# A sparse graph layer with its row search and its gathers in two phases, put into sixteen windows

## The chip, the cores and the metric

The kernel runs on all 8 cores of one Trainium2 chip; every core computes 1,024 rows of the output from inputs of its own, with no exchange between cores. The metric is the device time of the slowest core in microseconds. A core has TensorE (PE), VectorE (DVE), ScalarE (ACT), GpSimd (POOL) and SyncE (SP, which here only issues DMAs), each with an instruction stream of its own that runs in order; semaphores tie them together. 16 DMA engines move the data.

## The reference

```python
a_hat = adjacency + jnp.eye(adjacency.shape[0], dtype=adjacency.dtype)
dinv = jnp.sum(a_hat, axis=1) ** (-0.5)
a_norm = dinv[:, None] * a_hat * dinv[None, :]
support = x @ W.T + b
y = a_norm @ support                  # x: 8192 x 128, adjacency: 8192 x 8192
return _layernorm(x + y, axis=-1)     # over the 128 features, eps 1e-5
```

All is float32. Off the diagonal an entry of the adjacency is nonzero with chance 1/4096, and the diagonal is nonzero. A core with 1,024 rows of the output needs of the 7,168 other nodes j only those with a nonzero in one of its rows: the marked ones, 1,531 to 1,636 of them on a core with the inputs of the seed (1,599 on core 7). For each it needs the sum of the whole row j (8,192 entries, for dinv), x of j, and column j of its own rows.

## The kernel before, in words

The host gives each core `table` (for each other node j a line with the core's 1,024 own entries of column j and the 128 of x; a last line of zeros), `rest` (the other nodes' full rows, each in four pieces of 2,048), its own square block `own_cols` and its own x.

*Phase one, find.* 28 batches of B = 2 tiles of 128 lines come from `table` (columns only) through `c_ring`, 4 batches deep. ScalarE sums absolute values of each line (L418), a nonzero marks it. VectorE adds the batch to `own_sum` (L474, for the degrees of the core's own rows) and makes `marks` and `skip` (L478, L480) and running counts (L486); TensorE turns them into ranks with two bf16 matmuls of two columns (L657, L659); VectorE adds `skip` (L465). GpSimd then scatters, tile by tile, each marked line's number to place rank of a list in DRAM (L333, 56 indirect DMAs). Unmarked lines fall out of bounds. An early part of the list is read back after 16 tiles, so that three groups can be gathered before the whole list is there. After the loads of the four own batches SyncE reads the whole list back; VectorE and TensorE turn it into offsets.

*Phase two, groups.* For each 128 marked nodes GpSimd gathers the lines of `table` into `t_ring` (L342) and the four pieces of the rows into `a_ring` (L353; 12 places). VectorE sums the first 960 entries of each piece (L572) and ScalarE the other 1,088 (L432). TensorE makes the group's support from x (transpose L706, ScalarE's copy L439, matmul L710), VectorE adds the bias (L576) and the parts (deg, L589), GpSimd raises deg to -0.5 (L396), VectorE scales the support (L593), and TensorE adds the eight tiles columns x support into `ps_out` (L699). A 128x128 float32 matmul is two records in the trace. `groups` nests one `If` for each group, so that only as many run as the list has; group 0 comes last and closes the accumulation.

*Own block.* Its support (L675, L426, L683, L542), its degrees (L689, L382), `base`, which is the own x and support with the scales that let the output be normalised without a division (L557 to L567), the matmuls of base (L719) and the 64 tiles of the own block (L699, 128 records) run in the hole between the phases and at the start of phase two, while gathers are under way. At the end each pair of output tiles goes through statistics, GpSimd's root and the normalisation, and is stored.

## Time and profile before

| | us |
|---|---|
| timed runs, median (lowest to highest of 3) | 359.41 (358.48 to 361.07) |
| profiled execution, slowest core (7), span | 358.1 |
| spans of the other cores | 341.5 to 357.2 |
| busy in the span: PE, DVE, ACT, POOL | 97.6, 175.4, 156.0, 187.0 |
| moved by DMA | 96.15 MB, 268 GB/s on average |

The span goes from the first to the last instruction of a core. Core 2, with 1,531 marked nodes, has 12 groups to gather instead of 13. No engine is busy for much over half of the span.

### The profile page before, as it was taken

To read this page: it belongs to the slowest core of one execution; us is meant where nothing else is said; L and a number is where in the kernel's file an instruction comes from. 1 tells how busy PE (TensorE), PEld (TensorE's weight loads), DVE (VectorE), ACT (ScalarE), POOL (GpSimd) and SP (SyncE) were. 2 spreads that over 40 slices of the span, in tenths; PEclk is the share of its full clock that TensorE was granted. 3 is DMA by queue.
4 is the path that set the end of the run, shared out by engine and by line. 5 is a ranking of instruction groups with operands and counts; after the bars stand their busy time and mean duration, and the time that the engine had idled before them with its cause. 6 is when DMAs were issued, how large, how long until landed. Compare 5 with 4: busy or idle time off the path is not lost.

```text
span 358.1 us, 2865 instructions; the slowest of 8 cores (341.5 to 358.1 us)
## 1 busy us (share of the span) xinstructions
PE 97.6 (27%) x493; PEld 82.4 (23%) x493; DVE 175.4 (49%) x312; ACT 156.0 (44%) x255; POOL 187.0 (52%) x161
## 2 busy tenths in 40 slices
PE   0010110010110630015974325124043152351640
PEld 0000000000000630004964314224043042241420
DVE  0998879879789400127324343334343433434360
ACT  0899857657550100022424644254354442543620
POOL 9759896069888877781605534433434445200030
PEclk9999999999999999999995555565665555555685
DMA  6999999999999000599999999999999999996201
GB/s 156 322 279 306 319 297 323 326 320 321 311 312 292 10 2 2 151 303 327 323 335 332 337 332 337 338 319 342 327 336 339 329 334 338 309 331 259 105 14 46
DMA packets 22471, 96.15 MB, mean 268 GB/s; under 512 B 3773, under 2 KB 6077, under 8 KB 15933
## 3 DMA queue, kind: packets, MB, share of 16 engines
q0 software_dynamic: 11184, 60.22, 50.9%
q1 hardware_dynamic: 11260, 35.65, 31.9%
q14 instruction: 21, 0.17, 0.1%
q8 instruction: 6, 0.10, 0.1%
HBM read 96.89 MB, written 1.44 MB: 275 GB/s over the span
## 4 chain that ended last, share of the span: by engine, by line
DMA 59%; issue 15%; DVE 8%; PE 6%; ACT 6%; POOL 3%; SPq 1%; POOLq 1%; DVEq 0%; ACTq 0%
DMA a_ring<-rest,rest_at 37%; DMA c_ring<-table 16%; DMA own_block<-own_cols 6%; PE ps_out L699 5%; ACT ps_out L418 4%; DVE own_sum L474 3%; DVE parts L572 2%; POOL a_ring L353 2%; ACT a_ring L423 2%; PE ps_out L719 1%; SPq L270 1%; POOL own_dinv L382 0%; DVE base L567 0%; DVE own_sum L534 0%; DVE stats L610 0%
## 5 line engine op out<-in xcount | busy, mean ns | idle before, releaser
L333 POOL DMA_INDIRECT row_list<-own_support,rank_at x56 | 94.5, 1688 | 26.6 <-issue 13.5
L572 DVE TENSOR_REDUCE parts<-a_ring 128x1 f32<-128x960 f32 x52 | 59.4, 1151 | 73.0 <-DMA a_ring<-rest,rest_at 61.3
L353 POOL DMA_INDIRECT a_ring<-rest,rest_at x44 | 43.8, 995 | 85.1 <-ACT a_ring L432 71.4
L432 ACT ACTIVATE a_ring<-a_ring 128x1088 f32<-128x1088 f32 x52 | 57.6, 1108 | 32.0 <-DMA a_ring<-rest,rest_at 31.6
L699 PE MATMUL ps_out<-support,t_ring 128*128 128x128 f32 x192 | 43.0, 415 | 91.2 <-DVE support L593 91.2
L418 ACT ACTIVATE ps_out<-c_ring 128x1024 f32<-128x1024 f32 x55 | 55.9, 1016 | 24.5 <-DMA c_ring<-table 23.4
L474 DVE TENSOR_TENSOR own_sum<-own_sum,c_ring 128x2048 f32<-128x2048 f32 x27 | 61.9, 2293 | 9.3 <-DMA c_ring<-table 9.0
L699 PEld LDWEIGHTS ps_out<-support,t_ring 128*128 128x128 f32 x192 | 40.2, 318 | 93.7 <-issue 93.7
L432 ACT ACT_TABLE_LOAD x13 | 16.7, 1283 | 47.1 <-DMA a_ring<-rest,rest_at 35.1
L657 PE MATMUL ps_rank<-marks,before 128*128 128x2 bf16 x28 | 4.6, 163 | 92.7 <-DVE marks L478 92.7
L439 ACT COPY x_t<-ps_turn 128x128 f32<-128x128 f32 x13 | 3.5, 265 | 58.2 <-issue 33.0
L657 PEld LDWEIGHTS ps_rank<-marks,before 128*128 128x128 bf16 x28 | 2.9, 104 | 94.3 <-issue 94.3
L396 POOL TENSOR_TENSOR dinv<-deg,neg_half 128x1 f32<-128x1 f32 x12 | 6.9, 574 | 21.8 <-DVE deg L589 21.6
L593 DVE TENSOR_SCALAR support<-support,dinv 128x128 f32<-128x128 f32 x12 | 3.4, 286 | 25.6 <-POOL dinv L396 25.6
L699 PE MATMUL ps_out<-own_support,own_block 128*128 128x128 f32 x128 | 14.5, 276 | 0.0
L699 PEld LDWEIGHTS ps_out<-own_support,own_block 128*128 128x128 f32 x128 | 14.4, 192 | 0.1
L542 DVE TENSOR_TENSOR own_support<-ps_sup,bias 128x512 f32<-128x512 f32 x1 | 0.7, 691 | 24.6 <-DMA row_list<-own_support,rank_at 24.6
L471 DVE COPY own_sum<-c_ring 128x2048 f32<-128x2048 f32 x1 | 7.2, 7162 | 9.7 <-DMA c_ring<-table 9.7
L342 POOL DMA_INDIRECT t_ring<-table,table_at x10 | 10.4, 1036 | 1.8 <-issue 1.8
L423 ACT CAST a_ring<-zero 128x2048 f32<-128x2048 bf16 x6 | 11.3, 1880 | 0.0
L710 PE MATMUL ps_sup<-w_t_sb,x_t 128*128 128x128 f32 x26 | 8.4, 420 | 8.5 <-ACT x_t L439 7.3
L318 POOL MEMSET a_ring<- 128x2048 f32 x6 | 10.5, 1795 | 0.0
(87 smaller groups left out, 155.7 us busy)
## 6 DMA issues: line engine op xcount, KB each, us to landing
c_ring<-table SPq DMA_DIRECT2D x28, 1024.0 KB
own_block<-own_cols SPq DMA_DIRECT2D x4, 1024.0 KB, 20.0
row_list<-own_support,rank_at POOLq DMA_INDIRECT x56
a_ring<-rest,rest_at POOLq DMA_INDIRECT x44, 26.7
base<-x_own SPq DMA_DIRECT2D x1, 512.0 KB, 21.3
out<-base SPq DMA_DIRECT2D x4, 128.0 KB, 1.9
row_list<-t_ring SPq DMA_DIRECT2D x1, 448.0 KB
t_ring<-row_list SPq DMA_DIRECT2D x1, 448.0 KB
```

The source lines that it names most:

```text
L318: nc.gpsimd.memset(a_ring[:, k], 0.0).then_inc(ring_zeroed, 1)
L333: nc.gpsimd.indirect_dma_start(out=row_list, out_offset=bass.IndirectOffsetOnAxis(ap=rank_at[:, k:k + 1], axis=0), in_=row_entry[:, k], in ...
L342: nc.gpsimd.indirect_dma_start(out=t_row(g), out_offset=None, in_=table, in_offset=bass.IndirectOffsetOnAxis(ap=table_at[:, g:g + 1], axis=0),
L353: nc.gpsimd.indirect_dma_start(out=a_part(g, h), out_offset=None, in_=rest, in_offset=bass.IndirectOffsetOnAxis(ap=rest_at[:, h, g:g + 1], ...
L418: nc.scalar.activation(unused(k), c_ring[:, (k // B) % CRING, k % B], ACT.Abs, accum_out=col_abs[:, k:k + 1]).then_inc(found, 1)
L423: nc.scalar.copy(a_ring[:, k // B - 1], zero[:].to_broadcast([P, HALF])).then_inc(ring_zeroed, 1)
L432: nc.scalar.activation(share, share, ACT.Copy, accum_out=parts[:, g, H + h:H + h + 1]).then_inc(done, 1)
L474: nc.vector.tensor_tensor(own_sum[:], own_sum[:], tiles, ALU.add).then_inc(own_added, 1)
L572: nc.vector.tensor_reduce(parts[:, g, h:h + 1], a_part(g, h)[:, 0:V_COLS], AX_X, ALU.add).then_inc(done, 1)
L657: nc.tensor.matmul(ps_rank[b % 2][:, 0:B], before[:], marks[:, tiles], start=True, stop=False)
L699: done = nc.tensor.matmul(own_rows(r), columns[:, r * P:(r + 1) * P], s, start=False, stop=False)
L710: nc.tensor.matmul(ps_sup[:, 0:F], x_t[:], w_t[:], start=True, stop=True).then_inc(sup_done, 1)
```

## The change

The 7,168 other nodes are taken in W = 16 windows of 448 (4 tiles t of 112 partitions; partition p holds nodes 4p to 4p+3 of the window). A window is found, listed, gathered, summed and multiplied by itself, and the gathers of window w run while window w+1 is found (LAG = 2: window w-2 is summed and multiplied in the pass of window w).

- No list in DRAM and no scatter. The ranks of the marked nodes within a window come from four bf16 matmuls; from them VectorE makes for each of the four tiles a matrix of zeros and ones (node by slot, `onehot`), and TensorE multiplies it with the row numbers (`row_no`), which gives the row number of each of the CAP = 128 slots (`row_at`). Numbers are kept less NONE = 16384, so that an empty slot ends at REST: the zero line for the columns, out of bounds for the row pieces.
- For every window 128 lines of `own_t` (columns, 4 KB) are gathered again, and four pieces of the rows; x now lies behind the first piece. `a_ring` has 9 places, so the second to fourth piece of window w wait until the first to third of window w-2 are summed.
- Column blocks are loaded in halves of a window, `c_ring` holds 3 windows. The own block's loads are issued in windows 4 to 7, its support is made in window 8 (`OWN_AT`). VectorE adds columns in steps of 1,024 instead of 2,048; the own block's adds (`own_sums`), degrees, `base` and the 64 tiles of matmuls come behind the loop over windows.
- Windows 14 and 15 are summed and multiplied behind that.
- Marked nodes over 128 in a window would go through `over_list` and `over_group`, which gather them in groups of 128 behind the loop, under an `If`; with the inputs of the seed a window has 77 to 128 of them, so none runs.

In the diff, empty lines are left out.

```diff
+KP = 112
+T = 4
+WROWS = KP * T
+W = REST // WROWS
+TILES = W * T
+CAP = P
+LAG = 2
+C_WINDOWS = 3
+T_RING = 4
+S_RING = 2 * T
...
+            def load(w):
+                if w >= C_WINDOWS:
+                    sp.wait_ge(found, (w - C_WINDOWS + 1) * T)
+                    sp.wait_ge(own_added, (w - C_WINDOWS + 1) * T)
+                rows = own_t[w * WROWS:(w + 1) * WROWS].rearrange("(p t) i -> p t i", t=T)
+                for u in range(2):
+                    at = (w % C_WINDOWS) * T + 2 * u
+                    sp.dma_start(c_ring[0:KP, at:at + 2], rows[:, 2 * u:2 * u + 2])\
...
+            for w in range(W):
+                load(w)
+                if w == C_WINDOWS:
+                    sp.dma_start(w_t[:], w_t_in).then_inc(const_in, 16)
+                    sp.dma_start(bias[:], b_in.to_broadcast([P, F])).then_inc(const_in, 16)
+                    sp.dma_start(base[:], x_own.rearrange("(r p) f -> p r f", p=P)).then_inc(base_in, 16)
+                k = w - C_WINDOWS - 1
+                if 0 <= k < OWN_LOADS:
+                    n = OT // OWN_LOADS
+                    sp.dma_start(own_block[:, k * n:(k + 1) * n],
+                                 own_cols[k * n * P:(k + 1) * n * P].rearrange("(k p) i -> p k i", p=P))\
+                      .then_inc(own_in[k], 16)
...
+            def gather(w):
+                pool.wait_ge(at_ready, w + 1)
+                if w >= T_RING:
+                    pool.wait_ge(multiplied, w - T_RING + 1)
                 nc.gpsimd.indirect_dma_start(
+                    out=t_rows(w), out_offset=None, in_=own_t,
+                    in_offset=bass.IndirectOffsetOnAxis(ap=row_at[:, w:w + 1], axis=0),
+                    bounds_check=last_t, oob_is_err=False).then_inc(t_in[w % T_RING], 16)
...
+                for h in range(H):
+                    k = w * H + h - A_RING
+                    if k >= 0:
+
+                        pool.wait_ge(v_summed, k + 1)
+                        pool.wait_ge(a_summed, k + 1)
+                        if k % H == 0:
+                            pool.wait_ge(x_turned, k // H + 1)
...
+            pool.wait_ge(ring_zeroed, A_RING)
+            for w in range(W):
+                gather(w)
+                if w >= LAG:
+                    root(w - LAG)
...
+            for w in range(W):
+                find(w)
+                if w == OWN_AT:
+                    for n in range(2):
+                        act.wait_ge(own_turned, n + 1)
+                        nc.scalar.copy(own_x_t[:, n * BANK:(n + 1) * BANK], ps_sup[:]).then_inc(own_copied, 1)
+                if w >= LAG:
+                    sum_rows(w - LAG)
+            for w in range(W - LAG, W):
+                sum_rows(w)
...
+            def pick(w):
+                cols = slice(w * T, (w + 1) * T)
+                dve.wait_ge(found, (w + 1) * T)
+                nc.vector.tensor_scalar(marks[0:KP, cols], col_abs[0:KP, cols], 0.0, 1.0, ALU.not_equal, ALU.mult)\
                   .then_inc(mark_ready, 1)
+                nc.vector.tensor_scalar(skip[0:KP, cols], col_abs[0:KP, cols], 0.0, float(NONE), ALU.is_equal, ALU.mult)\
                   .then_inc(skip_ready, 1)
+                dve.wait_ge(ranked, w + 1)
+                dve.wait_ge(skip_ready, w + 1)
+                nc.vector.tensor_tensor(rank[0:KP, cols], ps_rank[0:KP], skip[0:KP, cols], ALU.add).then_inc(rank_ready, 1)
+                dve.wait_ge(rank_ready, w + 1)
+                if w >= 2:
+                    dve.wait_ge(indexed, w - 1)
+                for c in range(w * T, (w + 1) * T):
+                    nc.vector.tensor_scalar(onehot(c)[:, 0:CAP], slot_rank[0:KP, 0:CAP], rank[0:KP, c:c + 1], None,
+                                            ALU.is_equal).then_inc(onehot_ready, 1)
+                dve.wait_ge(indexed, w + 1)
+                nc.vector.tensor_scalar(row_at[:, w:w + 1], ps_at, float(NONE), float(REST), ALU.add, ALU.min)\
+                  .then_inc(at_ready, 1)
+            def add_columns(w):
+                for t in range(T):
+                    k = w * T + t
+                    dve.wait_ge(*c_landed(w, t))
+                    if k == 0:
+                        dve.wait_ge(own_zeroed, 1)
+                    else:
+                        dve.wait_ge(own_added, k)
+                    nc.vector.tensor_tensor(own_sum[0:KP], own_sum[0:KP], c_tile(w, t), ALU.add).then_inc(own_added, 1)
+            def sum_part(w, h):
+                dve.wait_ge(*a_landed(w, h))
+                nc.vector.tensor_reduce(parts[:, w, h:h + 1], a_cols(w, h)[:, 0:V_COLS], AX_X, ALU.add)\
+                  .then_inc(v_summed, 1)
+            def add_bias(w):
+                dve.wait_ge(sup_done, w + 1)
+                if w >= 2:
+                    dve.wait_ge(multiplied, w - 1)
+                nc.vector.tensor_tensor(support[:, w % 2], ps_sup[:, P:P + F], bias[:], ALU.add).then_inc(sup_ready, 1)
+            def scale(w):
+                dve.wait_ge(v_summed, (w + 1) * H)
+                dve.wait_ge(a_summed, (w + 1) * H)
+                nc.vector.tensor_reduce(deg[:, w:w + 1], parts[:, w], AX_X, ALU.add).then_inc(deg_ready, 1)
+                dve.wait_ge(dinv_ready, w + 1)
+                dve.wait_ge(sup_ready, w + 1)
+                nc.vector.tensor_scalar(support[:, w % 2], support[:, w % 2], dinv[:, w:w + 1], None, ALU.mult)\
+                  .then_inc(s_ready, 1)
...
+            def own_sums():
+                for k in range(OT):
+                    if k % (OT // OWN_LOADS) == 0:
+                        dve.wait_ge(own_in[k // (OT // OWN_LOADS)], 16)
+                    dve.wait_ge(own_added, TILES + k)
+                    nc.vector.tensor_tensor(own_sum[:], own_sum[:], own_block[:, k], ALU.add).then_inc(own_added, 1)
...
+            for w in range(W):
+                pick(w)
+                add_columns(w)
+                if w == OWN_AT:
+                    own_supports()
+                if w >= LAG:
+                    sum_part(w - LAG, 0)
+                    sum_part(w - LAG, 1)
+                    add_bias(w - LAG)
+                    sum_part(w - LAG, 2)
+                    sum_part(w - LAG, 3)
+                    scale(w - LAG)
+            own_sums()
...
+            def pick(w):
+                pe.wait_ge(mark_ready, w + 1)
+                if w >= 1:
+                    pe.wait_ge(at_ready, w)
+                cols = slice(w * T, (w + 1) * T)
+                nc.tensor.matmul(ps_rank, before[0:KP], marks[0:KP, cols], start=True, stop=False)
+                for t in range(1, T):
+                    done = nc.tensor.matmul(ps_rank[:, t:T], ones[0:KP], marks[0:KP, w * T:(w + 1) * T - t],
+                                            start=False, stop=t == T - 1)
+                done.then_inc(ranked, 1)
+                for t in range(T):
+                    c = w * T + t
+                    pe.wait_ge(onehot_ready, c + 1)
+                    done = nc.tensor.matmul(ps_at[0:CAP], onehot(c)[:, 0:CAP], row_no[0:KP, c:c + 1],
+                                            start=t == 0, stop=t == T - 1)
+                done.then_inc(indexed, 1)
+            def make_support(w):
+                pe.wait_ge(*a_landed(w, 0))
+                if w >= 1:
+                    pe.wait_ge(sup_ready, w)
+                nc.tensor.transpose(ps_sup[:, 0:P], a_part(w, 0)[:, PCOLS:PART], ident[:]).then_inc(x_turned, 1)
+                pe.wait_ge(x_copied, w + 1)
+                if w == 0:
+                    pe.wait_ge(const_in, 32)
+                nc.tensor.matmul(ps_sup[:, P:P + F], x_t[:], w_t[:], start=True, stop=True).then_inc(sup_done, 1)
...
+            for w in range(W):
+                pick(w)
+                if w == OWN_AT:
+                    own_supports()
+                if w >= LAG:
+                    g = w - LAG
+                    make_support(g)
+                    pe.wait_ge(s_ready, g + 1)
+                    pe.wait_ge(*t_landed(g))
+                    multiply(t_rows(g), support[:, g % 2], range(OT), first=g == 0).then_inc(multiplied, 1)
+            pe.wait_ge(at_ready, W)
+            nc.tensor.matmul(ps_total, ones[0:KP], marks[0:KP], start=True, stop=True)
+            pe.wait_ge(own_added, TILES + OT)
...
+            pe.wait_ge(sup_ready, W - LAG)
+            groups(pe, list_length(pe), over_group)
+            make_support(W - LAG)
             pe.wait_ge(base_ready, 1)
             for q in range(PAIRS):
                 nc.tensor.matmul(ps_out[:, q * BANK:q * BANK + 2 * F], ident[:], base[:, 2 * q:2 * q + 2],
-                                 start=True, stop=False)
-            with pe.If(length > P):
-                make_support(1)
+                                 start=False, stop=False)
             for k in range(OT):
-                pe.wait_ge(own_in[k // B], 16)
                 multiply(own_block[:, k], own_support[:, k], range(OT))
...
+            for w in range(W - LAG, W - 1):
+                pe.wait_ge(*t_landed(w))
+                pe.wait_ge(s_ready, w + 1)
+                multiply(t_rows(w), support[:, w % 2], range(OT)).then_inc(multiplied, 1)
+                make_support(w + 1)
+            pe.wait_ge(*t_landed(W - 1))
+            pe.wait_ge(*a_landed(W - 1, H - 1))
             for k in range(WARM):
+                nc.tensor.matmul(ps_idx[:], ident[:], own_block[:, 0, 0:BANK], start=True, stop=True)
+            pe.wait_ge(s_ready, W)
             for q in range(PAIRS):
+                multiply(t_rows(W - 1), support[:, (W - 1) % 2], (2 * q, 2 * q + 1), last=True).then_inc(out_done, 1)
```

## Rows read from the trace of the kernel before

**Rows 1.** The page, part two: the span in 40 equal slices.

```profile
GB/s 156 322 279 306 319 297 323 326 320 321 311 312 292 10 2 2 151 303 327 323 335 332 337 332 337 338 319 342 327 336 339 329 334 338 309 331 259 105 14 46
```

**Rows 2.** Busy time by stretch; last: granted clock, DMA share, GB/s.

```profile
18.00:108.00 90.00, 9.33 (x57) 5.99 (x57) 76.51 (x172) 63.80 (x107) 65.39 (x33) 1.00 0.99 312
...
126.00:135.00 9.00, 2.22 (x11) 2.13 (x10) 0.00 (x0) 0.00 (x0) 7.11 (x8) 1.00 0.03 2
...
153.00:324.00 171.00, 68.51 (x352) 60.68 (x352) 64.49 (x91) 72.59 (x117) 66.24 (x71) 0.63 1.00 330
```

**Rows 3.** Waits: who waited for whom, us in total, times, longest.

```profile
DVE own_support L542 <- DMA row_list<-own_support,rank_at: 24.6, 1, 24.6
```

**Rows 4.** Groups by line and shape: busy us, mean ns of one, idle before.

```profile
L474 DVE TENSOR_TENSOR own_sum<-own_sum,c_ring 128x2048 f32<-128x2048 f32 x27 | 61.9, 2293 | 9.3 <-DMA c_ring<-table 9.0
L572 DVE TENSOR_REDUCE parts<-a_ring 128x1 f32<-128x960 f32 x52 | 59.4, 1151 | 73.0 <-DMA a_ring<-rest,rest_at 61.3 <-issue 7.3 <-DMA a_ring<-rest,early_rest_at 4.4
L432 ACT ACTIVATE a_ring<-a_ring 128x1088 f32<-128x1088 f32 x52 | 57.6, 1108 | 32.0 <-DMA a_ring<-rest,rest_at 31.6 <-issue 0.2
...
L657 PE MATMUL ps_rank<-marks,before 128*128 128x2 bf16 x28 | 4.6, 163 | 92.7 <-DVE marks L478 92.7
...
L534 DVE TENSOR_TENSOR own_sum<-own_sum 128x1024 f32<-128x1024 f32 x1 | 1.2, 1226 | 0.1
```

**Rows 5.** Timeline at the start, ScalarE: start us, us, what, idle before.

```profile
13.61 1.03 ACT L418 ACTIVATE ps_out<-c_ring 128x1024 f32<-128x1024 f32 x1 [0.48 <-DMA c_ring<-table]
```

**Rows 6.** Timeline of the find phase, GpSimd and VectorE.

```profile
49.63 0.97 POOL L333 DMA_INDIRECT row_list<-own_support,rank_at  x1 [0.27 <-issue]
...
50.66 2.29 DVE L474 TENSOR_TENSOR own_sum<-own_sum,c_ring 128x2048 f32<-128x2048 f32 x1 [1.52 <-DMA c_ring<-table]
50.87 2.92 POOL L333 DMA_INDIRECT row_list<-own_support,rank_at  x1 [0.27 <-issue]
```

**Rows 7.** Timeline of the own block, 118 to 184 us.

```profile
118.61 1.08 PE L675 MATMUL ps_turn<-ident,base 128*128 128x128 f32 x4 [11.17 <-DMA base<-x_own]
...
123.10 1.91 PE L683 MATMUL ps_rank<-w_t_sb,c_ring 128*128 128x128 f32 x8
...
124.60 3.53 PEld L689 LDWEIGHTS ps_rank<-one,own_sum 128*128 128x128 f32 x16
...
158.16 1.68 POOL L382 TENSOR_TENSOR own_dinv<-own_deg,neg_half 128x8 f32<-128x8 f32 x1
...
164.12 3.60 PE L719 MATMUL ps_out<-base,ident 128*128 128x256 f32 x8 [7.66 <-DVE base L567]
...
168.86 14.53 PE L699 MATMUL ps_out<-own_support,own_block 128*128 128x128 f32 x128
```

**Rows 8.** Timeline behind it: the first group's matmuls, the next bias.

```profile
183.22 1.95 PE L699 MATMUL ps_out<-support,t_ring 128*128 128x128 f32 x16
...
186.51 0.29 DVE L576 TENSOR_TENSOR support<-ps_sup,bias 128x128 f32<-128x128 f32 x1 [4.05 <-PE ps_sup L710]
```

**Rows 9.** Timeline of one group's end in phase two.

```profile
214.19 0.16 DVE L589 TENSOR_REDUCE deg<-parts 128x1 f32<-128x9 f32 x1 [0.17 <-ACT a_ring L432]
...
215.88 0.57 POOL L396 TENSOR_TENSOR dinv<-deg,neg_half 128x1 f32<-128x1 f32 x1
216.62 0.28 DVE L593 TENSOR_SCALAR support<-support,dinv 128x128 f32<-128x128 f32 x1 [2.27 <-POOL dinv L396]
...
217.06 3.75 PE L699 MATMUL ps_out<-support,t_ring 128*128 128x128 f32 x16 [8.41 <-DVE support L593]
```

**Rows 10.** Timeline of the last group's sums and scale.

```profile
337.39 4.33 DVE L572 TENSOR_REDUCE parts<-a_ring 128x1 f32<-128x960 f32 x4 [7.27 <-issue]
...
341.90 0.16 DVE L601 TENSOR_REDUCE deg<-parts 128x1 f32<-128x9 f32 x1 [0.17 <-DVE parts L572]
...
342.93 0.29 DVE L604 TENSOR_SCALAR last_support<-last_support,dinv 128x128 f32<-128x128 f32 x1 [0.87 <-POOL dinv L401]
```

More of the change, by code:

```diff
@@ L607, in bank_stats @@
+            groups(dve, list_length(dve), over_group)
+            for w in range(W - LAG, W):
+                sum_part(w, 0)
+                sum_part(w, 1)
+                add_bias(w)
+                sum_part(w, 2)
+                sum_part(w, 3)
+                scale(w)
             def bank_stats(q):
@@ new lines, in multiply, with own_supports @@
+            def multiply(columns, s, tiles, first=False, last=False):
+                for r in tiles:
+                    done = nc.tensor.matmul(own_rows(r), columns[:, r * P:(r + 1) * P], s,
+                                            start=first and r % 2 == 0, stop=last and r % 2 == 1)
+                return done
+            def own_supports():
+                pe.wait_ge(base_in, 16)
+                pe.wait_ge(const_in, 32)
+                pe.wait_ge(sup_ready, OWN_AT - LAG)
+                for n in range(2):
+                    if n == 1:
+                        pe.wait_ge(own_copied, 1)
+                    for r in range(OT // 2):
+                        done = nc.tensor.transpose(ps_sup[:, r * P:(r + 1) * P], base[:, n * OT // 2 + r], ident[:])
+                    done.then_inc(own_turned, 1)
+                for n in range(2):
+                    pe.wait_ge(own_copied, 2)
+                    if n == 1:
+                        pe.wait_ge(own_sup_ready, 1)
+                    for r in range(OT // 2):
+                        at = (n * OT // 2 + r) * P
+                        done = nc.tensor.matmul(ps_sup[:, r * F:(r + 1) * F], own_x_t[:, at:at + P], w_t[:],
+                                                start=True, stop=True)
+                    done.then_inc(own_sup_done, 1)
+                pe.wait_ge(own_sup_ready, 2)
@@ L764 @@
             "b": b,
-        })
+        } | {f"rest{h}": np.ascontiguousarray(others[:, h * PCOLS:(h + 1) * PCOLS]) for h in range(1, H)})
     res = run_bass_kernel_spmd(build_program(), in_maps, core_ids=list(range(CORES)))
```

657 lines of the change are left out of this document (251 added, 406 removed).

## The prediction

> **What bounds the kernel now.** I read the forty slices first [rows 1]. DMA moves some 300 GB/s and more in two stretches, one for each phase: 312 GB/s in the find phase and 330 in the gather phase [rows 2]. Between them four slices and the row at 126 us show a hole of about 30 us (10, 2, 2 and 151 GB/s). The list of waits says why [rows 3]: VectorE sits 24.6 us waiting for the scatter of row numbers to DRAM, 56 indirect DMAs that GpSimd issues one by one. So the kernel is DMA-bound but for three pieces: some 5 us at the start, the hole of about 30, and from 324 on a tail of 34 us in which the last partial group and the normalisation run. The profile has 358.1 us of span and 359.4 as the median of the timed runs; I add 1.3 to a span.
>
> **Bytes.** Hardly changed. Before: 96.15 MB. After: 29.4 MB of column blocks, 4.2 of own columns, 1,599 marked rows on core 7 of 32 KB and a 512-byte x (53.2 MB), 16 gathers of 128 column rows of 4 KB whether filled or not (8.4 MB), about 1.2 of the rest: 96.3 MB. With the seed's inputs a window holds 77 to 128 marked rows, 100 on average, and none exceeds CAP, so the overflow code stays empty on every core. At 327 GB/s, between the two phases' rates, one window costs 1.84 + 0.52 + 3.33 = 5.69 MB, 17.4 us. If nothing but DMA counted, the loads would end at 5 + 294 = 299 us instead of about 335.
>
> **The new loop is a chain, and I cost it.** What the change adds is that one in-order pass of VectorE now holds find, columns and sums of a window, with TensorE and GpSimd in the chain. Take t = 0 at the end of `scale(w-3)` on VectorE.
> - TensorE multiplies 8 tiles of window w-3 first, 16 records, 3.76 us with all starts [rows 9], and only then comes to `pick(w)`. At the full clock the same 16 take 1.95 [rows 8]. VectorE writes marks and skip meanwhile (hidden, and ScalarE's four finds are done by then: 4 finds of 1.02 and 4 sums of 1.11, each with a read of its accumulator, and a copy, some 10 us a window [rows 4, 5]). The rank matmuls start at about 3.65.
> - Four small rank matmuls (163 ns each [rows 4], partly overlapped) and VectorE's add to the ranks: 0.85, to 4.5. Four one-hot tiles on VectorE run under TensorE's four f32 index matmuls, 8 records; 8 records of f32 weights took 1.91 [rows 7]. With two crossings of semaphores and the write of `row_at`: 2.55, to 7.05. That is 3.4 us of picking behind 3.65 of multiplication.
> - `add_columns`: four adds of 1024 columns, 1.23 each [rows 4], each waiting for the one before (0.09 of gap): 5.3, to 12.35.
> - Four sums of 960 columns, 4.33 together [rows 10], and the bias 0.28: to 16.95.
> - `deg`, root, scale. In the trace of before from the start of deg to the end of the scaled support it was 2.71 us when GpSimd was busy with a gather [rows 9]. Here GpSimd has four gathers to issue after the first sum, each 1.0 with 0.27 between, so it comes to the root at about 17.7; end at 18.7.
>
> So a turn (one window's pass) takes 18.7 us at the half clock. TensorE works nearly 8 us on end in each turn, and the trace's granted clock in the gather phase is 0.63 on average, so some of these index matmuls will go at the higher one; I take 18.5. That is above the 17.4 of DMA: the chain, not DMA, sets the loop. Of the gain nothing is left here: before, adds (61.9 us) and sums (59.4) lay in different phases, each under a DMA stream; now they lie in one line.
>
> **Start.** The second MB of columns was being found from 13.61 on, two tiles of 1.1 [rows 5]; here the fourth tile is found at about 15.2. Turns 0 and 1 have no multiply and no sums: 3.6 + 5.3 = 8.9 each; turn 2 has sums, 15.2. Ends at 24, 33 and 48.3. By the chain alone the loop would end at 48.3 + 13 x 18.5 + 4 = 293. The 4 is the own supports at window 8: transposes, two copies and 2 x 8 records took from 118.61 to 125.0 [rows 7], against VectorE's 5.3 of adds, with two bias adds of 0.7 behind.
> But early on DMA is behind. SyncE may run three windows ahead and also asks for the own columns (4.2 MB) and x in windows 3 to 7, all of it on a queue of its own beside the gathers. If that queue gets its half of the engines whenever it has work, the gathers of window w-2, needed in turn w, are complete when (w-1) x 3.85 + (w+3) x 1.84 + 4.85 MB have moved. For w = 5 that is 34.9 MB, 5 + 107 = 112 us, plus 2.6 for what follows the last sum: turn 5 ends at 114 and not at 104. From there the chain is the later: turn 15 ends at 114.3 + 10 x 18.5 + 4 = 303. The bounds of this term are 0 and 11 us, since the trace has no stretch with two long queues; I take the upper. The Trainium skill, "DMA: Bandwidth & Descriptors" (Queues, rings and completion order), says that each DMA engine goes round-robin between the queue rows that have work, packet by packet; by that rule the upper value holds, and in order of issue the lower.
>
> **Tail.** `own_sums` and all that hangs on it moved behind the loop, with nothing on TensorE to hide under. Eight adds 10.5; own degrees 3.5; deg 0.2; own_dinv 1.7; from own_dinv's end at 159.84 to TensorE's start on base at 164.12, 4.3 [rows 7]: base starts at +20.2. Then TensorE in order: base, 128 records of own columns, 16 of window 14; these took 164.12 to 185.17 with one support between them [rows 7, 8], so 19.9. Support of window 15 and its bias, 1.6 (to 186.80) [rows 8]. Only then two last sums 2.2, deg and its wait 0.3, root and scale 1.1: +45.3. VectorE's own sums of 14 and half of 15 are hidden under TensorE. What follows the last scaled support is as before, from 343.2 to 358.1 [rows 10]: 14.9. Tail 60.2. Before, the own block's 20 us lay under a full DMA stream, so hiding them cost nothing; here DMA has run dry some 20 us into the tail.
>
> **Sum.** 303.3 + 60.2 + 1.3 = 364.8 against 359.4: 1.5% slower; I say 365. The hole of 30 us is gone, and the loop (chain over DMA and the late start) and the tail give it all back.
>
> **Rivals.**
> 1. *The DMA start is not late.* Gathers are served in order of issue, the chain runs from the start: 293 + 60.2 + 1.3 = 354.5, 1.4% faster. For it: the first gathers are issued from 18 us on, ahead of most column blocks they would compete with. Against: two queues.
> 2. *TensorE's clock* ends on the other side too. In the find and gather phases matmuls come in bursts with idle time between, and 16 records take 3.76; after 20 us of unbroken work at 168.86 they take 1.95 [rows 7, 8]. If the 8 us of work per turn bring and hold the full level, multiply and index matmuls give back 1.8 + 0.9 us a turn, the chain falls below DMA, and the DMA line 5 + (15 x 5.69 + 6.5) MB / 327 GB/s + 2.6 = 288 decides: 288 + 60.2 + 1.3 = 350. It decides from about 1 us a turn on. The Trainium skill, "TensorE: Matmul & The Clock Gate" (Part 1: The HAM clock gate), says that the throttled state is the default and activity releases it, idle time brings it back; the fall of the granted clock to 0.63 agrees. Against the rival: 10 us of each turn have no matmul.
> 3. *The change does what it looks made for*: 299 us of DMA plus the two windows' last sums and the short end, about 325. It needs the chain at 16 or less and the own block's work under the loads; the program order forbids the second.
> 4. *GpSimd is locked out.* An indirect DMA that takes 0.97 alone took 2.92 beside an add of VectorE [rows 6]. The first two gathers of a window fall into the four adds; if they get through only behind them, the four others and the root slip, 19.5 a turn: 376.
>
> **How the numbers follow.** Forecast with its range 359 to 372: 0.50. Rival 1: 0.18. Rival 2: 0.12. Rival 3: 0.05. Rival 4 and unseen waits of the same size: 0.15. The range 349 to 377 leaves out rival 3, half of rival 4's far end and little else. Times of this kernel within 1% (355.8 to 363.0) can't be told from no change. Faster: rivals 2 and 3 whole and six tenths of 1, 0.28. Same: the rest of 1 and a third of the forecast, 0.24. Slower: 0.48.
>
> **What would show it.** In the slices of after no hole, a granted clock of half in the loop and DMA at 0.90 to 0.95 of share from 120 us on. VectorE's turns 18.5 us apart after turn 5, counted from one `scale` to the next; `marks` waiting for nothing, the rank add waiting for TensorE. Column blocks landing long before use, gathers of windows 1 to 3 being waited for by the sums. The last gather landed about 300 us, base ready at 323, TensorE without a gap for 20 us, then the sums of window 15. It is wrong if `at_ready` comes under 2.5 us after the multiplication, if adds and sums overlap TensorE's multiplication (the order forbids it for the pick alone), or if `own_sums` finds its time in waits of the loop.

## The result and the profile after

| | before | after |
|---|---|---|
| timed, median of 4 runs each (lowest to highest), us | 360.24 (358.48 to 362.21) | 424.0 (415.17 to 428.54) |
| span of the slowest core in the profile, us | 358.1 | 427.0 (core 3; the others 398.3 to 414.9) |

The ratio is 1.160, with a 95% interval of 1.149 to 1.171; it and the comparisons below take the faster two of the four runs after (415.17 and 421.11, middle 418.1), since the other two lie over 1.5% above the fastest and count as slow. So the change costs some 58 us. The forecast was 365, 53 below 418, and its range 349 to 377: the sign is right and the size is far off. The profiled execution is the highest of the four, 428.5; the sums below go against its span, where the forecast has 363.5.

First the slices of the page (tenths of busy DMA, then GB/s), the queues (packets, MB, share of 16 engines) and the HBM line:

```profile
DMA  7999999999999999999979999999899595600001
GB/s 187 235 273 295 264 330 281 234 258 238 247 227 238 240 263 233 238 242 240 265 295 262 293 253 326 241 324 275 314 251 325 189 317 186 229 0 8 0 2 51
...
q0 software_dynamic: 11520, 62.85, 50.1%
q1 hardware_dynamic: 7600, 34.74, 33.6%
...
HBM read 110.76 MB, written 0.52 MB: 261 GB/s over the span
```

The hole of [rows 1] is gone, as forecast. But where [rows 1] has 310 to 340, these slices have 230 to 300 for two thirds of the span, while DMA is as busy as before. The same in stretches (as in [rows 2]; last come granted clock, DMA share and GB/s):

```profile
18.00:108.00 90.00, 17.61 (x90) 15.58 (x90) 42.20 (x69) 30.49 (x57) 25.12 (x24) 0.78 1.01 270
108.00:198.00 90.00, 19.71 (x93) 17.41 (x93) 34.58 (x59) 25.29 (x47) 19.59 (x20) 0.54 1.02 241
198.00:288.00 90.00, 31.66 (x148) 27.73 (x148) 47.81 (x79) 38.74 (x72) 24.48 (x25) 0.54 0.98 280
```

Against 312 and 330 GB/s in [rows 2], at the same share of 1.0. (The run with 128 zero lines below differs from this kernel in nothing that its time shows. Its profile has a span of 417.9 us and 269, 237 and 288 GB/s in the same stretches.) So each byte holds the engines for longer. The queue lines say on which: the loads of SyncE (q1) take 33.6% of 427.0 for 34.74 MB, 4.13 us a MB; before they took 3.20 (31.9% of 358.1 for 35.65 MB). GpSimd's queue goes from 3.03 to 3.40.

Who pays is in the waits (us in total, times, longest):

```profile
ACT a_ring L390 <- DMA a_ring<-rest,row_at: 120.8, 36, 7.7
...
DVE marks L424 <- ACT junk L383: 55.1, 11, 21.7
...
ACT junk L383 <- DMA c_ring<-own_t: 45.7, 11, 13.9
DVE parts L453 <- DMA a_ring<-rest,row_at: 37.4, 9, 7.2
DVE rank L430 <- PE ps_idx L634: 29.4, 16, 4.1
...
DVE support L468 <- POOL dinv L340: 19.5, 16, 1.8
```

The scatter's wait of [rows 3] is gone. In its place `marks` waits for ScalarE's finds, which wait for the column blocks: 55 us that the forecast had at nothing. The gathers are late for the sums by another 37.

One turn late in the loop, VectorE, from one scaled support to the next; then TensorE in the same turn:

```profile
348.59 0.29 DVE L468 TENSOR_SCALAR support<-support,dinv 128x128 f32<-128x128 f32 x1 [1.50 <-POOL dinv L340]
...
353.14 0.16 DVE L430 TENSOR_TENSOR rank<-ps_idx,skip 112x4 f32<-112x4 f32 x1 [4.12 <-PE ps_idx L634]
...
355.87 0.16 DVE L438 TENSOR_SCALAR row_at<-ps_idx 128x1 uint32<-128x1 f32 x1 [1.51 <-PE ps_idx L640]
356.04 5.21 DVE L449 TENSOR_TENSOR own_sum<-own_sum,c_ring 112x1024 f32<-112x1024 f32 x4
...
363.49 2.20 DVE L453 TENSOR_REDUCE parts<-a_ring 128x1 f32<-128x960 f32 x2
...
367.50 0.29 DVE L468 TENSOR_SCALAR support<-support,dinv 128x128 f32<-128x128 f32 x1 [1.47 <-POOL dinv L340]
```

```profile
349.13 3.75 PE L656 MATMUL ps_out<-support,t_ring 128*128 128x128 f32 x16 [11.12 <-DVE support L468]
352.68 0.21 PE L632 MATMUL ps_idx<-marks,before 112*128 112x4 bf16 x1
...
353.92 1.84 PE L640 MATMUL ps_idx<-row_no,s_ring 112*128 112x1 f32 x8 [0.95 <-DVE s_ring L435]
```

This is the forecast chain: multiply, ranks, one-hot tiles and index matmuls, adds, sums, root and scale, 18.9 us with no wait for DMA in it. Here DMA is no bound. The lag behind the forecast was made before it. The ends of `scale` on VectorE, each with its turn's length, show where:

| turn | forecast end | measured end | added to the lag |
|---|---|---|---|
| 5 | 114 | 138.5 | 24.5 |
| 7 | 151 | 209.5 | 34 (two turns of 34.7 and 36.2 for 18.5) |
| 8 | 173.5 | 232.4 | 0.4 |
| 15 | 303 | 367.8 | 6 (seven turns, 19.3 on average; turn 11 alone 24.7) |

And the tail, TensorE:

```profile
389.51 3.52 PE L726 MATMUL ps_out<-base,ident 128*128 128x256 f32 x8
392.87 14.46 PE L656 MATMUL ps_out<-own_support,own_block 128*128 128x128 f32 x128
407.16 1.95 PE L656 MATMUL ps_out<-support,t_ring 128*128 128x128 f32 x16
```

`base` starts 21.7 us behind the loop (forecast 20.2); the tail is 59.2 us (forecast 60.2). So 64.5 us of lag lie in the loop, 58.5 of them by the end of turn 7. Turn 2 ends at 57.0 (forecast 48.3) and turn 3 takes 18.6; then turns 4 to 7 take 37.2, 25.7, 34.7 and 36.2, where column blocks, own columns and gathers all want the engines.

### The profile page after: what moved, and what is told of

It reads as the page before. It is cut to its first block, busy times and chain, and to the rows that moved or that the text cites. A ratio compares the mean times of both kernels' runs of the same rounds, so it can differ in the third digit from the quotient of the medians.

```text
span 427.0 us, 3229 instructions; the slowest of 8 cores (398.3 to 427.0 us)
## 1 busy us (share of the span) xinstructions
PE 128.6 (30%) x679; PEld 114.6 (27%) x679; DVE 210.9 (49%) x355; ACT 150.3 (35%) x281; POOL 108.2 (25%) x119
## 2 busy tenths in 40 slices
DMA packets 19146, 97.86 MB, mean 229 GB/s; under 512 B 3616, under 2 KB 5920, under 8 KB 8992
## 3 DMA queue, kind: packets, MB, share of 16 engines
q1 hardware_dynamic: 7600, 34.74, 33.6%
HBM read 110.76 MB, written 0.52 MB: 261 GB/s over the span
## 4 chain that ended last, share of the span: by engine, by line
DMA 21%; DVE 20%; PE 19%; another core or an unknown queue 17%; issue 12%; ACT 5%; POOL 3%; DVEq 1%; POOLq 0%; ACTq 0%; SPq 0%
DMA a_ring<-rest,row_at 18%; PE ps_out L656 10%; DVE parts L453 7%; DVE own_sum L449 7%; PE ps_idx L640 5%; ACT a_ring L390 3%; DMA c_ring<-own_t 3%; DVE own_sum L484 2%; ACT junk L383 2%; POOL a_ring L333 2%; POOL dinv L340 1%; PE ps_sup L676 1%; DVE s_ring L435 1%; PE ps_idx L697 1%
## 5 line engine op out<-in xcount | busy, mean ns | idle before, releaser
L390 ACT ACTIVATE a_ring<-a_ring 128x1088 f32<-128x1088 f32 x64 | 70.7, 1106 | 120.8 <-DMA a_ring<-rest,row_at 120.8
L656 PE MATMUL ps_out<-support,t_ring 128*128 128x128 f32 x256 | 55.3, 404 | 166.6 <-DVE support L468 166.6
L453 DVE TENSOR_REDUCE parts<-a_ring 128x1 f32<-128x960 f32 x64 | 71.2, 1145 | 40.0 <-DMA a_ring<-rest,row_at 37.4
L333 POOL DMA_INDIRECT a_ring<-rest,row_at x64 | 64.2, 1003 | 96.2 <-DVE parts L453 61.3
L383 ACT ACTIVATE junk<-c_ring 112x1024 bf16<-112x1024 f32 x64 | 66.7, 1043 | 45.7 <-DMA c_ring<-own_t 45.7
L449 DVE TENSOR_TENSOR own_sum<-own_sum,c_ring 112x1024 f32<-112x1024 f32 x64 | 78.4, 1225 | 5.3
L321 POOL DMA_INDIRECT t_ring<-own_t,row_at x16 | 21.1, 1316 | 147.8 <-DVE row_at L438 140.6
L640 PE MATMUL ps_idx<-row_no,s_ring 112*128 112x1 f32 x128 | 24.5, 313 | 15.0 <-DVE s_ring L435 15.0
L640 PEld LDWEIGHTS ps_idx<-row_no,s_ring 112*128 112x128 f32 x128 | 23.6, 277 | 15.9 <-issue 15.9
L340 POOL TENSOR_TENSOR dinv<-deg,neg_half 128x1 f32<-128x1 f32 x16 | 9.1, 570 | 48.6 <-DVE deg L465 48.3
L435 DVE TENSOR_SCALAR s_ring<-slot_rank,rank 112x128 f32<-112x128 f32 x64 | 14.2, 285 | 2.7 <-DVE rank L430 2.5
L656 PE MATMUL ps_out<-own_support,own_block 128*128 128x128 f32 x128 | 14.5, 275 | 0.0
```

The costliest lines, as they stand in the source:

```text
L321: nc.gpsimd.indirect_dma_start(out=t_rows(w), out_offset=None, in_=own_t, in_offset=bass.IndirectOffsetOnAxis(ap=row_at[:, w:w + 1], axis= ...
L333: nc.gpsimd.indirect_dma_start(out=a_part(w, h), out_offset=None, in_=rest[h], in_offset=bass.IndirectOffsetOnAxis(ap=row_at[:, w:w + 1], ...
L340: nc.gpsimd.tensor_tensor(dinv[:, w:w + 1], deg[:, w:w + 1], neg_half[:, 0:1], ALU.pow)\
L383: nc.scalar.activation(junk[0:KP, k % 2], c_tile(w, t), ACT.Abs, accum_out=col_abs[0:KP, k:k + 1]).then_inc(found, 1)
L390: nc.scalar.activation(share, share, ACT.Copy, accum_out=parts[:, w, H + h:H + h + 1])\
L435: nc.vector.tensor_scalar(onehot(c)[:, 0:CAP], slot_rank[0:KP, 0:CAP], rank[0:KP, c:c + 1], None, ALU.is_equal).then_inc(onehot_ready, 1)
```

## Experiments

All ratios are to the kernel before on the same chip, with 95% intervals. Differences to the changed kernel are taken from its 418.1 us and checked against the ratios.

**Why does a byte cost more?** Four answers, with the letters that the expectations give them: slots left empty, which make DMA engines read lines in vain (S); the many fetches of the one zero line (Z); two queues at work together (Q); transfers that span 112 partitions (P).

Empty slots first, alone, in the kernel before: ten gathers more in phase two, all of whose 128 lines fall out of bounds.

```diff
+            nc.gpsimd.memset(none_at[:], REST * H + 1).then_inc(none_set, 1)
...
+                        nc.gpsimd.indirect_dma_start(
+                            out=c_ring[:, 1 + g % 3].rearrange("p b i -> p (b i)"), out_offset=None, in_=rest,
+                            in_offset=bass.IndirectOffsetOnAxis(ap=none_at[:], axis=0),
+                            bounds_check=last_rest, oob_is_err=False).then_inc(extra_in, 16)
```

> The kernel before, and behind each group from the fourth on (10 of them) one more gather of 128 lines of 8 KB whose indices are all out of bounds, so nothing is written. In this phase DMA is full. Theory S (an empty slot costs its engine as much as a full one): 10 x 1.05 MB at 330 GB/s = 32 us more, ratio 1.08 to 1.10. Theories Z (the empty slots' zero line, which all engines read at once, is slow) and Q (the two queues slow each other): the skipped gathers cost only GpSimd's issue, 0 to 3 us, ratio 1.00 to 1.01.

359.37 us, ratio 0.995 (0.991 to 0.998). The HBM lines of the kernel before and of this one:

```profile
HBM read 96.89 MB, written 1.44 MB: 275 GB/s over the span
```

```profile
HBM read 107.37 MB, written 1.44 MB: 304 GB/s over the span
```

The 10.5 MB of skipped lines (10 x 128 x 8 KB) are counted as read and cost no time. The 110.76 MB of the changed kernel are such a count too, and no cause.

Then gathers of 112 slots in the changed kernel, in plain order of rank:

```diff
+SL = 112
...
-                    out=t_rows(w), out_offset=None, in_=own_t,
+                    out=t_rows(w)[0:SL], out_offset=None, in_=own_t,
...
-                        out=a_part(w, h), out_offset=None, in_=rest[h],
+                        out=a_part(w, h)[0:SL], out_offset=None, in_=rest[h],
```

> The kernel after with 112 slots for a window instead of 128 and slots in plain order; the few marked rows beyond 112 in a window (none on core 7, 4 of 16 windows on core 5) are left out. Empty slots fall from 449 to 193 on core 7. Theory S: 8.5 MB of skipped row pieces and 1 MB of zero lines less, 29 us at 327 GB/s, to about 395. Theory Z: 256 of 449 reads of the zero line gone, so more than half of the unforeseen 60 us, to about 390. Theory Q: only the 1 MB, 3 us, to about 420.

448.64, ratio 1.240 (1.233 to 1.247): *slower* by some 30 us than the changed kernel, though it moves less. All three expectations had it faster. Its rate (core 7):

```profile
18.00:108.00 90.00, 16.96 (x90) 14.92 (x89) 40.77 (x68) 30.54 (x57) 24.86 (x24) 0.76 1.01 246
...
198.00:288.00 90.00, 27.22 (x132) 23.45 (x132) 44.20 (x74) 30.98 (x58) 21.56 (x22) 0.54 0.94 229
```

Now the gathers also span 112 partitions, and the rate falls further. That turned me from the empties to the span. But this run changes the order of the slots as well, and the run after the next shows that this alone costs some 20 of the 30 us; 8.6 are left for the 112 slots.

Each empty slot fetches a zero line of its own, of 128, instead of the one:

```diff
-                nc.vector.tensor_scalar(row_at[:, w:w + 1], ps_at, float(NONE), float(REST), ALU.add, ALU.min)\
+                nc.vector.tensor_scalar(row_at[:, w:w + 1], ps_at, float(NONE), none_no[:], ALU.add, ALU.min)\
```

> The kernel after with 128 zero lines instead of one, so that the empty slot of partition p reads line p of them: the same bytes, no line read by more than one slot. Theory Z: most of the unforeseen 60 us go, 370 to 380. Theories S and Q: no change, 415 to 428.

421.41, 1.163 (1.155 to 1.172): the same as the changed kernel. The zero line is no cause.

128 slots again, but in plain order of rank:

```diff
-            nc.gpsimd.iota(slot_rank[:], pattern=[[8, 2], [64, 2], [1, 8], [16, 4]], base=0, channel_multiplier=0,
+            nc.gpsimd.iota(slot_rank[:], pattern=[[1, P]], base=0, channel_multiplier=0,
```

> The kernel after with the slots in plain order, 128 of them: ranks 0 to 127 lie on partitions 0 to 127, so the empty slots lie on the last 28 partitions instead of being spread over all 16 DMA engines. Theory S: it doesn't matter which engine skips, no change (within 1%). Theories Z and Q, and any in which a skipped line is free: the engines that serve the first 64 partitions then carry 64 full lines of each gather while the others carry 36, so a gather takes as long as 128 full ones, some 28% of 183 us, 30 to 50 us slower.

440.0, 1.215 (1.207 to 1.223): some 20 us above the changed kernel (19 above the run with 128 zero lines, taken beside it). Neither expectation met: theory S had no change, the others 30 to 50. Empties are free, but not where they lie: in plain order the filled slots are the first hundred or so partitions, in the changed kernel they are spread over all 128. The DMA share fits this: 0.86 from 198 to 288 us, where the changed kernel has 0.98.

**The rate by itself.** A program that only moves data, in six stages of 1 MB transfers (0.9 MB on 112 partitions): loads on 128 partitions, on 112, gathers on 128, on 112, both together on 128, then loads on 112 beside gathers on 128.

```python
STAGES = (("l", 128, 16, 0, 0), ("l", 112, 18, 0, 0), ("g", 0, 0, 128, 16), ("g", 0, 0, 112, 18),
          ("b", 128, 12, 128, 12), ("b", 112, 12, 128, 12))
...
                    sp.dma_start(c_ring[0:parts, n % RING],
                                 own_t[row:row + 2 * parts].rearrange("(p k) i -> p k i", k=2))\
```

> A kernel that only moves data, on all 8 cores, in six stages with a stop between: (1) 16 loads of column blocks, 128 partitions x 8 KB; (2) 18 on 112 partitions; (3) 16 gathers of 8 KB lines on 128 partitions; (4) 18 on 112; (5) 12 loads of 128 partitions beside 12 gathers of 128; (6) 12 loads of 112 beside 12 gathers of 128. All slots are filled; the output isn't computed. Theory P (a transfer on 112 partitions is dealt to the 16 engines so that they get in one another's way at the SBUF): 310 to 330 GB/s in stages 1, 3 and 5, 230 to 260 in 2 and 4, between 230 and 290 in 6. Theory Q (two queues at once slow each other): 310 to 330 in stages 1 to 4, 230 to 260 in both 5 and 6.

One row for each stage (GpSimd's busy time, granted clock, DMA share, GB/s):

```profile
6.00:52.00 46.00, 0.00 (x0) 1.00 1.00 330
60.00:118.00 58.00, 0.00 (x0) 1.00 1.02 261
130.00:175.00 45.00, 12.99 (x14) 1.00 1.00 336
186.00:240.00 54.00, 13.18 (x14) 1.00 1.02 259
252.00:318.00 66.00, 8.78 (x9) 1.00 1.00 345
330.00:396.00 66.00, 7.91 (x8) 1.00 1.02 278
```

Loads on 112 partitions run at 261 GB/s where those on 128 run at 330; gathers likewise, 259 and 336. Two queues at once lose nothing (345), and loads on 112 pull a mixed stream down to 278. That is close to the 270 and 280 of the changed kernel's first and last stretch; the 241 of the middle one is below every stage here, and this program doesn't explain it. The share stays at 1.0 throughout. The Trainium skill, "SBUF — State Buffer" (Door 1: The DMA port swizzle), says that DMA bandwidth goes by how many of 16 ports the partitions reach, and lists which partitions go to which port. By its table partitions 112 to 127 are half of four ports, so 112 partitions still reach all 16; if the fullest port set the time, 112 would keep 7/8 of the rate, an estimate of 289 to 294 GB/s. The rows show a larger loss: 0.79 and 0.77 are left. Why, no run here shows.

**Undo the span alone.** The half windows are loaded on 128 partitions; the 16 rows more per tile are not used. Same chain, same gathers, 4.2 MB more.

```diff
-                rows = own_t[w * WROWS:(w + 1) * WROWS].rearrange("(p t) i -> p t i", t=T)
+                rows = own_t[w * WROWS:w * WROWS + P * T].rearrange("(p t) i -> p t i", t=T)
...
-                    sp.dma_start(c_ring[0:KP, at:at + 2], rows[:, 2 * u:2 * u + 2])\
+                    sp.dma_start(c_ring[:, at:at + 2], rows[:, 2 * u:2 * u + 2])\
```

> The kernel after, with each half window of columns loaded on 128 partitions instead of 112: the 16 more lie beyond the window, are loaded too (4.2 MB more in all) and not used. Theory P: DMA is back at some 325 GB/s, the loop is the chain's again, and the time the forecast's, 360 to 375. Theory Q: 4.2 MB more at 240 GB/s, 17 us slower than the kernel after, 435 to 445.

379.49, 1.057 (1.052 to 1.062): some 38 us faster with *more* bytes, though 4 us above the expectation.

```profile
18.00:108.00 90.00, 21.14 (x105) 18.99 (x105) 45.12 (x75) 34.23 (x64) 28.69 (x28) 0.76 0.99 327
108.00:198.00 90.00, 33.95 (x163) 29.52 (x163) 49.35 (x87) 38.46 (x73) 24.35 (x25) 0.54 0.99 329
198.00:288.00 90.00, 28.61 (x153) 26.50 (x153) 54.36 (x93) 45.76 (x84) 28.53 (x30) 0.56 0.97 325
```

327 GB/s, the figure of the forecast. Here its terms can be read off one by one. Turn 8 ends at 189.1 and turn 15 at 318.3:

```profile
188.86 0.29 DVE L468 TENSOR_SCALAR support<-support,dinv 128x128 f32<-128x128 f32 x1 [0.89 <-POOL dinv L340]
...
317.99 0.29 DVE L468 TENSOR_SCALAR support<-support,dinv 128x128 f32<-128x128 f32 x1 [1.48 <-POOL dinv L340]
```

seven turns of 18.45 us (forecast 18.5). Turn 5 ends at 123.3; the forecast's formula with 2.10 MB a window for the blocks gives 121. Turn 8, with the own supports, takes 28 instead of 22.5. The tail is 60.1. So the 14.5 us that this run lies above the forecast are accounted for: 7 for the added bytes, 2.3 more by turn 5 and 5.6 in turn 8.

Two lines of its page show what the full rate does not mend (busy us, mean ns of one, idle before):

```profile
L383 ACT ACTIVATE junk<-c_ring 112x1024 bf16<-112x1024 f32 x64 | 66.8, 1044 | 46.0 <-DMA c_ring<-own_t 46.0
...
L424 DVE TENSOR_SCALAR marks<-col_abs 112x4 bf16<-112x4 f32 x16 | 2.7, 169 | 35.4 <-ACT junk L383 35.4
```

ScalarE still waits 46 us for column blocks, and `marks` still 35 of the 55 us for ScalarE.

**Same span, other load.** The own block's loads go into windows 10 to 13 of the changed kernel, where the chain is the bound:

```diff
-                k = w - C_WINDOWS - 1
+                k = w - 10
```

> The kernel after with the loads of the own block in windows 10 to 13 instead of 4 to 7. The forecast had DMA late in the first turns because SyncE's queue runs ahead. If total bytes at a low rate set the loop (theories P and Q), the 4.2 MB only move, and what the early turns win (15 us) comes back later except where the chain leaves DMA idle: 5 to 12 us faster, 410 to 418. If the run-ahead were the main cause, 20 to 40 us faster.

407.65, 1.133 (1.125 to 1.142): some 10 us of 58 come back with the slow loads untouched, as the first expectation had it. Turn 5 ends at 139.3, no earlier than before; turns 6 and 7 take 18.1 and 20.3 instead of 34.7 and 36.2, and later turns lose part of it again. From 108 to 198 us DMA moves 289 GB/s instead of 241, so the lowest rate of the changed kernel goes with the own block's loads; how they lower it is not shown.

**128 partitions without more bytes.** Two windows of 448 rows share seven tiles of 128; the fourth is halved between them. `tiles_of` gives the even window four tiles to load and the odd one three.

```diff
-KP = 112
+KP = P
+PAIR = 2 * WROWS
...
+            return T - w % 2
...
+                half = slice(0, HALF) if w % 2 == 0 else slice(HALF, P)
```

> The kernel after with two windows sharing seven full tiles: the even one has three tiles of 128 partitions and the lower half of a fourth, the odd one its upper half and three more. All column loads span 128 partitions and no line is loaded twice, so bytes are those of the forecast. Theory P and the forecast's chain: turns of 18 us once DMA has caught up (seven adds for two windows instead of eight), loop end at about 300, 357 to 367. Theory Q: 415 to 425.

446.31, 1.238 (1.232 to 1.243), by one core: core 0 takes 443.0, the other seven 361.5 to 366.0. On core 0 one window has 130 marked rows, so the overflow code ran. That says nothing of the span, except on the seven. With the halves taken the other way round no window exceeds 126:

```diff
+                half = slice(HALF, P) if w % 2 == 0 else slice(0, HALF)
```

> e8_pairs with the other halves of the shared tile: the even window has its upper half, and no window holds more than 126 marked rows. Runs of 8 to 16 KB as in e8. If long runs made the 7 us: slowest core 361 to 368 us. If core 0's late overflow had left the others more of the memory: as e11, 372 to 376.

369.41, 1.027 (1.022 to 1.031). The page:

```profile
GB/s 187 302 280 317 253 334 329 323 339 330 326 345 338 325 300 339 328 330 335 320 344 307 303 348 282 331 329 348 299 343 184 313 101 293 5 7 3 2 2 58
DMA packets 19658, 96.63 MB, mean 262 GB/s; under 512 B 3764, under 2 KB 6068, under 8 KB 10164
...
q1 hardware_dynamic: 8112, 34.74, 28.8%
```

The same 34.74 MB now cost 3.06 us a MB. Some 48 us are back, with one caution: seven tiles for two windows are eight adds fewer on VectorE, 9.8 us at 1.225. Turn 5 ends at 116.2.

Plain row order in these tiles, so that a load has runs of 4 KB a partition (the halves change, and no window overflows):

```diff
-                rows = own_t[first:first + n * P].rearrange("(p t) i -> p t i", t=n)
+                rows = own_t[first:first + n * P].rearrange("(t p) i -> p t i", t=n)
```

> e8_pairs with the lines dealt to tiles in plain order, so that the windows are those of the kernel after and none holds more than 128 marked rows; in e8_pairs one window of core 0 held 130 and its overflow groups ran, the other seven cores took 361.5 to 366. Loads have runs of 4 KB instead of 8 to 16. Forecast's chain with DMA at its rate: slowest core 362 to 368, as the seven cores there.

374.47, 1.046 (1.040 to 1.052), 5 us above the last and above its expectation. The windows also hold other counts of marked rows, so run length alone is not shown to cost the 5 us.

**Is the chain the other bound?** TensorE multiplies window w-3 behind the pick of window w instead of ahead of it, and the own block's adds go one into each turn from 8 on, its degrees into turn 15:

```diff
+                if w > LAG:
+                    block_of(w - LAG - 1)
...
+                if w >= OWN_AT:
+                    add_own(w - OWN_AT)
```

> e6_wide_loads, and TensorE picks window w before it multiplies w-3 instead of after, the own block's adds lie one to a turn in turns 8 to 15, and the own degrees are taken in turn 15. By the forecast's chain the multiplication (3.65 us of a turn) leaves it, so DMA sets the turns (5.95 MB, 18.2 us), and 14 us leave the tail: 350 to 364 against 379.5. If the chain was not what the tail and the late turns hung on: 375 to 385.

> Both: the seven shared tiles and the new order. The chain has 15 to 16 us a turn and DMA 17.4, so the loop goes by DMA and ends at about 288; base starts 6 us behind it instead of 20; 333 to 347, faster than the kernel before. If taking the multiplication out of the chain gives nothing: as e8_pairs less 10.

> The same mend for e10_pairs_reordered, whose seven cores without overflow took 344 to 354. 350 to 356, 1 to 3% faster than the kernel before. It is not the 335 to 340 that the chain alone would let it have, as the sums still wait for gathers that share DMA with the loads.

> e10_pairs_reordered with the other halves: 345 to 353 if the run length makes the difference, which is 2 to 4% faster than the kernel before; 355 to 358 as e12 if not.

| the edit on | without | with | ratio to before |
|---|---|---|---|
| wide loads | 379.49 | 367.29 | 1.018 (1.013 to 1.022) |
| pairs (one core overflows) | 446.31 | 433.5 | 1.195 (1.183 to 1.208) |
| pairs by rows | 374.47 | 356.83 | 0.995 (0.992 to 0.998) |
| pairs, upper halves | 369.41 | 353.20 | 0.982 (0.979 to 0.986) |

Each time 12 to 18 us come off. The traces show where: in the last row the loop ends 4.5 us earlier (304.8 for 309.3, though each turn from 8 on holds an add more) and the tail takes 48.0 us instead of 59.5; with wide loads the loop ends 2.5 us later and the tail takes 45.8 instead of 60.1. So what comes off is mostly the own adds' time in the tail. The multiply, out of the chain, made room for them in the turns; its worth alone was not measured. The first two expectations were too low: 350 to 364 with wide loads, and 333 to 347 with pairs, where even the seven cores without overflow took 344 to 354. On VectorE of the last one the wait for TensorE in the rank add is 0.55 us instead of 4.12:

```profile
256.03 0.16 DVE L460 TENSOR_TENSOR rank<-ps_idx,skip 128x4 f32<-128x4 f32 x1 [0.55 <-PE ps_idx L667]
...
263.26 1.23 DVE L512 TENSOR_TENSOR own_sum<-own_sum,own_block 128x1024 f32<-128x1024 f32 x1
```

This kernel, 353.20, beats the one before (359.26 beside it) by 1.8%. Own loads three windows later:

```diff
-                k = w - C_WINDOWS - 1
+                k = w - 7
```

> e14 with the own block's loads in windows 7 to 10 instead of 4 to 7. Where DMA sets the turns the bytes only move: within 1% of e14. If the late first turns shift everything behind them, as the forecast's start term has it: 5 to 10 us faster than e14.

353.04, 0.982 (0.979 to 0.986): no difference. With loads at full rate there is nothing left to give back there; some 10 us came back above, where a like move met slow loads. Turn 5 ends at 116.4 here and at 117.4 without the edit, though only one of the four own loads is asked for by 110 us here and all four by 95 us there; the forecast's formula prices the three, 3.1 MB, at some 10 us.

## Why the prediction was wrong

- **Bytes: the step that failed.** "At 327 GB/s, between the two phases' rates, one window costs 1.84 + 0.52 + 3.33 = 5.69 MB, 17.4 us." The bytes were right (97.86 MB moved, core 3 having more marked rows than core 7), the rate was not. I took the rate of transfers over 128 partitions [rows 2] for loads that the change puts on 112. The front of the text has it in plain view: 4 tiles of 112 partitions. At the 241 GB/s of 108 to 198 us the window costs 23.6 us, and DMA, not the chain, sets the loop until 209 us. The wide loads give some 38 us back in spite of 4.2 MB more, the pairs 48 with eight adds fewer; the miss was 53.
- **"The chain, not DMA, sets the loop."** Wrong up to turn 8, right from there but for turn 11 (24.7 us, 6.9 of them VectorE's waits for gathers): 18.9 for the turn shown, 18.4 on average over the last four of the changed kernel, 18.45 with wide loads. Its parts: multiply 3.75 for 3.76; `row_at` written 7.15 us into the turn for 7.05; adds 5.2 for 5.3. Taking the multiply out of it and the own adds out of the tail gives 12 to 18 us together.
- **Late start: near in size, wrong in its way.** With full-rate loads and no added bytes turn 5 ends at 116.2 against 114 (104 if gathers were served in order of issue); in the changed kernel it is 138.5, since the term was made with the same wrong rate. But the forecast had the gathers land last and the column blocks long before use. With wide loads it is the blocks that are late: 46.0 us of ScalarE's waits, 35.4 of `marks`. And taking own loads away from these turns moved the end of turn 5 by 1 us at full rate (116.4 for 117.4), where the formula has some 10, and by nothing in the changed kernel (139.3 for 138.5), where it has 13 or more. So the formula's 114 is in part luck, and what makes the blocks late is not shown. The Trainium skill, "DMA: Bandwidth & Descriptors" (Queues, rings and completion order), has each DMA engine take the queue rows with work in turn. The start is as late as the forecast made it by that rule, but these two runs don't fit the formula, so the traces here neither confirm nor refute the rule.
- **Own supports at window 8, +4.** 0.4 off in the changed kernel, but 5.6 short with wide loads and 3.4 with the pairs; there they are no longer hidden behind late data. Small, and not followed up.
- **Tail.** 59.2 for 60.2; `base` 1.5 us late, the short end 2.2 us shorter.
- **Rivals.** The start is late, so not the first. TensorE's granted clock is 0.54 from 108 to 288 us, with 3.75 us for 16 records and 1.95 only behind the unbroken 14.46, so not the second. The third has the own block's work still in the tail. GpSimd is not locked out: the gathers of columns, some of which fall into the adds, took 1.32 on average and those of rows 1.00, against the 2.92 of [rows 6]. None of the four, nor the range, had a DMA rate below those of [rows 2]: I never priced the rate as an assumption of its own.
- **What I said would show it.** I expected DMA at 0.90 to 0.95 of share, `marks` waiting for nothing and column blocks long before use. It was 1.0, 55 us, and 45.7 us of ScalarE waiting for the blocks. None of the three tells the low rate by itself: with wide loads, at 327 to 329 GB/s, they are 0.99, 35.4 and 46.0. Some 20 us of the wait of `marks` go with the rate; the rest is the late blocks, a second thing that the forecast had at nothing. What told the rate was GB/s.

Open: why 112 partitions cost as much as 21 to 23% in rate, why the changed kernel falls to 241 GB/s while it also loads the own block, why column blocks come late at full rate, and what of the 5 us between the last two versions with pairs is run length.

## What to carry to other kernels

Before bytes are costed at an old rate, compare the partition span of each recurring transfer with that of the transfers the rate was read from: here 112 instead of 128 cost some 38 us or more, the edits of the order 12 to 18. Two phases joined into one in-order stream of an engine add up their times where each lay under DMA before, so put what nobody waits for (here the multiply) behind what the other engines wait for. A capacity that data may exceed needs the counts of every core: one window with 130 rows for 128 slots made core 0 77 us later than any other.

## What the runs showed of the hardware that was not expected

- DMA's busy share is no rate: 1.00 at 330 and at 336 GB/s, 1.02 at 261 and 259, in the same program.
- Gathers whose lines all fall out of bounds are counted in the HBM read figure and take no time (10.5 MB, 0.995 of the time).
- Where the filled slots of a gather lie is worth some 20 us here (440.0 against 418.1, and against 421.4 in the run taken beside it), with the same lines fetched.
- Two long queues together moved 345 GB/s, no less than either alone (330 and 336).
